# The result adds of the first ten expert tiles, cut into two half-row transfers

## The edit

For the first ten tiles the add is issued as two indirect DMAs, one for each half of the 1024 features. The output is seen as 2 KB half rows, so VectorE computes a second table of indices, 2 * idx + h. Each half has a semaphore of its own (`d_yh`) and waits for the same half of the tile before it only. The first whole add of sequence 0 after that waits for both halves of all ten tiles; a buffer `ysb` is free when both halves have landed.

```diff
+def whole(i):
+    return NTH[i] - (LEAD if ORDER[i][0] == 0 else 0)
...
+    idxh = place_at("idxh", [128, 2, LEAD], I32)
...
+            if n == 0:
+                v.wait_ge(v_rt, b + 76)
+                for h in range(2):
+                    v.tensor_scalar(idxh[:, h, :], idx[n][:, 0:LEAD], 2.0, float(h),
+                                    ALU.mult, ALU.add).then_inc(v_ih, 1)
+                v.wait_ge(v_ih, 2)
             v.tensor_copy(wsl[n], tab[:, NJ:2 * NJ]).then_inc(v_rt, 1)
...
-            if i >= NYS:
-                v.wait_ge(d_y[ORDER[i - NYS][0]], 16 * NTH[i - NYS])
+            if i >= NYS + LEAD:
+                v.wait_ge(d_y[ORDER[i - NYS][0]], 16 * whole(i - NYS))
+            elif i >= NYS:
+                for h in range(2):
+                    v.wait_ge(d_yh[h], 16 * (i - NYS + 1))
...
-            if NTH[i] > 1:
-                g.wait_ge(d_y[n], 16 * (NTH[i] - 1))
-            g.indirect_dma_start(dout[n], bass.IndirectOffsetOnAxis(idx[n][:, j:j + 1], 0),
-                                 ysb[i % NYS], None, compute_op=ALU.add).then_inc(d_y[n], 16)
+            at_rows = bass.IndirectOffsetOnAxis(idx[n][:, j:j + 1], 0)
+            if i < LEAD:
+                for h in range(2):
+                    if i:
+                        g.wait_ge(d_yh[h], 16 * i)
+                    g.indirect_dma_start(dout[n].rearrange("r (h f) -> (r h) f", h=2),
+                                         bass.IndirectOffsetOnAxis(idxh[:, h, j:j + 1], 0),
+                                         halves(ysb[i % NYS])[h], None,
+                                         compute_op=ALU.add).then_inc(d_yh[h], 16)
+                return
+            if n == 0 and whole(i) == 1:
+                for h in range(2):
+                    g.wait_ge(d_yh[h], 16 * LEAD)
+            elif whole(i) > 1:
+                g.wait_ge(d_y[n], 16 * (whole(i) - 1))
+            g.indirect_dma_start(dout[n], at_rows, ysb[i % NYS], None, compute_op=ALU.add).then_inc(d_y[n], 16)
```

More of the change, by code:

```diff
@@ L303, in build_program @@
     d_y = [sem(f"d_y{n}") for n in range(N_SEQ)]
+    d_yh = [sem(f"d_yh{h}") for h in range(2)]
     t_md = sem("t_md")
@@ L340, in build_program @@
     v_rt = sem("v_rt")
+    v_ih = sem("v_ih")
     v_y = sem("v_y")
@@ L1412, in pool @@
         for n in range(N_SEQ):
-            g.wait_ge(d_y[n], 16 * NJ)
+            g.wait_ge(d_y[n], 16 * (NJ - LEAD if n == 0 else NJ))
+        for h in range(2):
+            g.wait_ge(d_yh[h], 16 * LEAD)
     def sp(y):
@@ L1499, in sp @@
         for n in range(N_SEQ):
-            y.wait_ge(d_y[n], 16 * NJ)
+            y.wait_ge(d_y[n], 16 * (NJ - LEAD if n == 0 else NJ))
+        for h in range(2):
+            y.wait_ge(d_yh[h], 16 * LEAD)
     with nc.Block() as block:
```

## The computation

```python
h = _layernorm(x) * (1 + cb) + sb
...
comb = jnp.where(topk_mask, w / total, 0)           # 2 of 8 experts for each token
y = jnp.einsum('bsd,edf->bsef', h, expert_W) + expert_b
out = jnp.einsum('bsef,bse->bsf', y, comb) / 2
x = x + gb * out
```

## Baseline

| | before |
|---|---|
| median of 3 runs | 1061.77 us (1060.54 to 1063.81) |
| the profiled execution, time | 1064.41 us |
| the profiled execution, span of its slowest core | 1062.8 us |
| spans of the 8 cores | 1049.4 to 1062.8 us |
| PE busy, share of the span | 869.1 us, 82% |
| POOL busy, share of the span | 218.8 us, 21% |
| chain that ended last: DMA of the adds, share of the span | 26% |
| adds: issue of the first and of the last | 659.8 us, 1053.0 us |

### Its profile

One profiled execution on the slowest core, in us unless ns is written; L12 is line 12 of the kernel. 1 busy time (PEld: TensorE's weight loads), 2 busy tenths in 40 slices (PEclk: granted clock), 3 DMA queues, 4 the chain that ended last, 5 costly groups with the idle time before them and its releaser, 6 DMA issues.

```text
span 1062.8 us, 16635 instructions; the slowest of 8 cores (1049.4 to 1062.8 us)
## 1 busy us (share of the span) xinstructions
PE 869.1 (82%) x5168; PEld 424.6 (40%) x5264; DVE 442.8 (42%) x763; ACT 471.2 (44%) x998; POOL 218.8 (21%) x182
## 2 busy tenths in 40 slices
PE   3535478898999898899767845798999998999994
PEld 0112244455544443444335413443444443444441
DVE  1458877931214633433676434632222222222221
ACT  3112124442344544556422324264665665665562
POOL 0200000000000000000000201233555555455552
PEclk9767789999999999999888876799999999999997
DMA  9899722366483299654899792456998989898888
GB/s 268 183 233 216 150 93 88 113 110 91 78 136 64 28 213 229 213 179 160 181 233 237 187 267 44 78 98 125 188 161 157 169 158 185 165 167 159 155 166 129
DMA packets 58697, 166.14 MB, mean 156 GB/s; under 512 B 7660, under 2 KB 7660, under 8 KB 58616
## 3 DMA queue, kind: packets, MB, share of 16 engines
q0 software_dynamic: 35536, 95.01, 53.2%
q1 hardware_dynamic: 23080, 70.06, 20.3%
HBM read 131.06 MB, written 67.64 MB: 187 GB/s over the span
## 4 chain that ended last, share of the span: by engine, by line
DMA 42%; PE 31%; issue 11%; DVE 9%; ACT 3%; SPq 2%; POOL 1%; DVEq 0%; POOLq 0%; ACTq 0%; another core or an unknown queue 0%
DMA out<-ysb,idx 26%; DMA xo<-x 8%; PE psC L514 5%; PE psA L579 3%; DMA out<-xo 3%; PE psA L596 3%; PE psB L596 2%; DMA WM<-wmod 2%; PE psA L447 2%; DVE lnst L937 2%; PE psB L579 2%; DMA xb<-x 2%; DVE lnst L843 2%; PE psA L692 2%; SPq L1460 1%
## 5 line engine op out<-in xcount | busy, mean ns | idle before, releaser
L1365 POOL DMA_INDIRECT out<-ysb,idx x78 | 123.2, 1579 | 227.9 <-DMA out<-ysb,idx 127.0
L1330 ACT ACTIVATE hgT<-psC,shift,scale 128x128 bf16<-128x128 bf16 x312 | 113.3, 469 | 89.1 <-PE psC L672 89.1
L692 PE MATMUL psA<-EXP,hgT 128*128 x622 | 147.1, 391 | 4.6 <-issue 4.3
L1330 ACT ACTIVATE hgT<-psT,shift,scale 128x128 bf16<-128x128 bf16 x312 | 113.3, 468 | 82.3 <-PE psT L672 82.3
L692 PE MATMUL psB<-EXP,hgT 128*128 x586 | 136.4, 385 | 3.4 <-issue 1.5
L1127 DVE SCALAR_TENSOR_TENSOR ysb<-psA,wsl,gb 128x1024 f32<-128x1024 f32 x39 | 50.0, 1283 | 140.8 <-PE psA L697 133.0
L1127 DVE SCALAR_TENSOR_TENSOR ysb<-psB,wsl,gb 128x1024 f32<-128x1024 f32 x39 | 50.1, 1284 | 134.0 <-PE psB L697 120.7
L692 PEld LDWEIGHTS psA<-EXP,hgT 128*128 128x128 bf16 x624 | 61.4, 101 | 74.1 <-issue 13.2
L692 PEld LDWEIGHTS psB<-EXP,hgT 128*128 128x128 bf16 x624 | 60.5, 99 | 68.3 <-issue 5.7
L1351 POOL DMA_INDIRECT hg<-h2scr,idx x78 | 77.3, 991 | 23.8 <-issue 22.2
L1337 POOL DMA_DIRECT2D EXP<-expw x8 | 7.0, 884 | 294.7 <-remote 144.7
(11 more groups left out here) (228 smaller groups left out, 1277.3 us busy)
## 6 DMA issues: line engine op xcount, KB each, us to landing
xb<-x SPq DMA_DIRECT2D x32, 512.0 KB, 4.7
xo<-x SPq DMA_DIRECT2D x32, 512.0 KB, 6.9
EXP<-expw POOLq DMA_DIRECT2D x8, 2048.0 KB, 38.1
out<-xo SPq DMA_DIRECT2D x32, 512.0 KB, 9.0
WM<-wmod SPq DMA_DIRECT2D x16, 512.0 KB, 18.7
h2scr<-h2b SPq DMA_DIRECT2D x32, 256.0 KB, 8.7
WMB<-wmod POOLq DMA_DIRECT2D x2, 2048.0 KB, 30.9
WM<-wmod POOLq DMA_DIRECT2D x2, 2048.0 KB, 24.5
```

The lines of the kernel that those rows point to most:

```text
L692: t.matmul(halves(y)[h], hgT[i % 3][:, k, :], pieces[w][0], start=(k == 0), stop=False)
L1330: m = s.activation(hgT[i % 3][:, k, :], psH[i % 2][:, 128 * k:128 * k + 128], AF.Identity, bias=shift[:, k, n:n + 1], scale=scale[:, k, n: ...
L1365: g.indirect_dma_start(dout[n], bass.IndirectOffsetOnAxis(idx[n][:, j:j + 1], 0), ysb[i % NYS], None, compute_op=ALU.add).then_inc(d_y[n], 16)
```

## Expected

The lead was taken as bound by one chain of adds, each waiting for the last to land, not by TensorE or DMA engines. 7 times 1.5 is 10.5 us gained, less 1.5 us, giving 1053 us, range 1043 to 1062.

## Timing with the edit

Change in run time: -0.47%.

The change made the kernel faster by about half a per cent: 1058.18 us in the median of 21 runs (1052.11 to 1086.97), before 1063.07 us (21 runs, 1060.3 to 1068.6). The ratio is 0.9953, 95% interval 0.9938 to 0.9968, that is 3.4 to 6.6 us.

What follows compares the result with a forecast made beforehand.

Steps and rivals of the forecast that it cites:

- estimates of 4.5 to 5.5 us for the landing of a half and of 0.75 us for its issue: In the lead, tiles 0 to 9: each half moves half the bytes but keeps its start-up, against 6.2 to 7.2 us before.
- the two VectorE operations: Small added operations on VectorE, claimed to cost under 1 us, before the first gather is needed.
- 7 times 1.5 is 10.5 us: Gain in the lead: 5.9 us a tile in place of 7.45, over 7 tiles (tile 2 to tile 9).
- a start 10.5 us earlier goes through to the end: After the lead, adds of both sequences set the pace, about 4.7 us a tile; the gain stays, less 1.5 us.
- One tile costs TensorE about 4.6 us ..., so its tiles are waiting: In the lead, finished tiles were claimed to wait for adds, up to six result buffers; cost from the chain at 889 to 898.
- 5.9 us: Forecast time a tile in the lead with two chains of half adds, in place of 7.45 us.
- The old pace: Time a tile in the lead before the change: 7.45 us, from adds issued at 683.95 to 736.09 over 7 tiles.
- The rival, that rows of 2 KB land hardly sooner than rows of 4 KB: In the lead, both halves need 7.3 us or more behind each other; time about 1067 us; slower had chance 0.11.
- The doubled work of GpSimd: In the lead, two adds and a gather, about 5 us a tile; in the rival this delays gathers.

## Review

### Why the prediction had the way right and the size wrong

The main cause of the measured gain is the one forecast: ahead of the change, the first ten adds of sequence 0 were one chain, each waiting until the one before had landed, 7.2 us a tile, while the DMA engines were only 0.59 busy. With two half row adds that have chains of their own, a tile costs 6.1 us (42.7 us over the 7 tiles from 2 to 9), because a half lands in 5.0 us and the two run side by side. It is the overlap that does it: with both halves held to one chain, a tile cost 8.2 us and the kernel was 1.05% slower than before the change. And it is the landing of a half that sets the new pace from tile 5 on: with the right halves left out, tiles 5 to 9 took 22.9 us against 23.6 us, though GpSimd had half the adds to write. The estimates of 4.5 to 5.5 us for the landing of a half and of 0.75 us for its issue held (5.0 and 0.7 us), and the two VectorE operations took 0.25 us together.

What the prediction did not have is the way by which the gain reaches the end: through TensorE, which needs the gathers, and these stand behind the adds on GpSimd. The gather of tile 15 is issued behind the add of tile 9. The chain that ended last on core 6 before the change (start us, us, what) goes from the adds of tiles 8 and 9 to that gather, and from it to TensorE, which transposes tile 15 (`psC`) ahead of the matmuls of tile 14 (`psA`):

```profile
721.14 6.51 DMA out<-ysb,idx
728.43 0.39 POOL out L1365
730.30 6.80 DMA hg<-h2scr,idx
737.24 0.61 PE psC L672 x8
737.93 5.30 PE psA L692 x16
```

TensorE's timeline shows the wait of 3.97 us for it, and with the change, on the same core, none in the same place (no bracket, no idle time):

```profile
737.24 0.61 PE L672 MATMUL psC<-id,hg 128*128 128x128 bf16 x8 [3.97 <-DMA hg<-h2scr,idx]
```

```profile
729.73 0.62 PE L685 MATMUL psC<-id,hg 128*128 128x128 bf16 x8
730.18 3.62 PE L705 MATMUL psA<-EXP,hgT 128*128 x16
```

From 715 to 765 us TensorE waited 3.5 to 5.2 us for gathers on the cores before, and 0 to 1.3 us with the change. Behind the wait of 3.97 us the 16 matmuls of tile 14 took 5.30 us in place of 3.62: the granted clock was 0.50 (1.2 GHz) from 738.8 to 740.3 us and 1.00 (2.4 GHz) again from 741.8. In all, the results of tiles 10 to 15 took 29.6 us before and 23.2 us with the change. Five tiles at TensorE's own 4.53 us (0.55 + 3.45 + 0.53 in its chain) are 22.7 us, so about 7 us was all that could be won there, and 6.4 us were.

The prediction named 1053 us, 8.8 us under the 1061.77 us that it had for the kernel before; measured were 4.9 us (3.4 to 6.6) under 1063.07 us. The step that failed is the sum: "7 times 1.5 is 10.5 us" for the lead, with the claim that a start 10.5 us earlier goes through to the end. The adds of tile 10 and behind started only 4.8 us earlier, and in two kernels in which they started earlier still the results came no sooner. The lead's part, term by term:

- A term was left out, +3.0 us at the end of the lead. The sum counted the pace of one chain from tile 2 to tile 9 and took over the old step of 3.1 us to tile 10. But the right half of a tile is issued behind the left one, so tile 10 came 6.1 us after the left half of tile 9. With the right halves left out the step was 3.1 us again. With tile 10 issued ahead of the last right half it was 3.1 us too, but tile 11, which waits for that half, then came 12.8 us behind the left half of tile 9 in place of 9.3 us.
- "One tile costs TensorE about 4.6 us ..., so its tiles are waiting" was read from a late stretch. In tiles 2 to 5 results came only every 6.4 us, so there the adds could not go at 5.9 us. TensorE's chain of that time on core 6 with the change shows why (start us, us, what): a part of the other sequence's routing, `psG`, takes 1.94 us ahead of the expert's matmuls.

```profile
680.73 1.94 PE psG L652 x16
682.67 0.45 PE psC L685 x8
683.12 3.45 PE psA L705 x16
686.57 0.53 PE psA L710 x2
687.10 1.94 PE psG L652 x16
```

  0.45 + 3.45 + 0.53 + 1.94 is 6.37 us, the pace that was measured. It made the 7 tiles 1.4 us longer than the 41.3 us forecast. TensorE was busy 49.74 of the 52 us in the very row from which the idle DMA engines were read, and the results of tiles 2 to 10 took 42.0 us before and with the change.
- The old pace was taken from the slowest core, 7.45 us a tile; over the eight cores it is 7.2 us. That is 1.6 us over 7 tiles which were not there to be gained on most cores.

By these terms: 52.1 us of the old pace less 41.3 us gives 10.8 us (rounded to 10.5 in the forecast); less 1.6 us, less 1.4 us, less 3.0 us leaves 4.8 us, the difference in the trace.

That the earlier start goes through held for these 4.8 us: tile 10 to the last tile takes 314.0 us before, 313.6 us with the change and 314.1 us with one chain. By the traces it does not hold further. The five kernels (the three others than before and the change on another chip) show where it stops, by the time at which the gather of tile 15 was issued, counted from the result of tile 10, and what the results of tiles 10 to 15 took:

| | gather of tile 15 issued after | results of tiles 10 to 15 |
|---|---|---|
| both halves on one chain | 19.8 us | 38.0 us |
| before | 11.3 us | 29.6 us |
| the change | 6.4 us | 23.2 us |
| tile 10 ahead of the last right half | 3.2 us | 23.3 us |
| left halves alone | 2.8 us | 23.6 us |

The last two kernels add tile 10 another 3.1 and 3.8 us sooner than the change, and the results come no sooner: TensorE hardly waits there any more. (With the left halves alone the time was 0.9931 of that before, 0.9901 to 0.9960, the change 0.9953, so a gain of some us more is not excluded by the times.) So the 3.0 us of the first term explain when tile 10 is added; that they cost the kernel time is not shown. Behind tile 15 the results take 294 to 296 us in all five kernels, 281 us by TensorE's own pace for 62 tiles; there the adds run close behind the results and both stand in the chain that ended last, and which of them makes up the rest was not tested.

The rival, that rows of 2 KB land hardly sooner than rows of 4 KB, did not come: 5.0 us against 6.2 to 7.2 us. The doubled work of GpSimd (1.55 us for a half as for a whole add) did not make the gathers later either: that of tile 15 was issued 6.4 us after the result of tile 10, before 11.3 us.

### What to carry to other kernels

A chain of dependent transfers that leaves the DMA engines half idle can be cut along a dimension in which its parts don't depend on each other; what makes the gain is that each part waits for its own part only. Price such a change by the landing time of a part, by the rate at which the stage before delivers in that very stretch, and by the last part of the last transfer, which comes an issue or two later than the first. Then follow the saved time to the engine that needs it, here TensorE by way of the gathers behind the adds: no more can be won than that engine lost by the chain, however much sooner the transfers go.

### What the runs showed of the hardware

A half row add moves half the bytes, but its landing fell only from 6.2 to 7.2 us to 5.0 us (4.7 to 5.9 on an undisturbed core), so by this difference 2.8 to 3.8 us of it, an estimate from these two sizes, do not go with the bytes. The Trainium skill, page "DMA: Bandwidth & Descriptors", section "Anatomy of one DMA — SWDGE (gpsimd) path", fits a transfer issued by GpSimd as 2.0 us plus its bytes at 436 GB/s; an estimate by that page is 3.2 us for 512 KB and 2.6 us for 256 KB. The runs agree that a large part is fixed, but these adds into DRAM took about twice as long, and the half saved 1.2 to 2.2 us in place of 0.6 us.

GpSimd needed the same 1.55 us to write an add of 128 half rows as of 128 whole rows, and 1.0 us for a gather of 128 rows of 2 KB; so the cost did not go with the bytes of a row, and it differed between the two kinds of transfer. Cutting an add in two without the overlap therefore lost time, since the second half is issued 1.8 us behind the first and lands in the same 5 us: 8.2 us a tile in place of 7.2 us.

After TensorE had waited 3.97 us for a gather, its granted clock fell to 0.50 (1.2 GHz) between 738.8 and 740.3 us on core 6, and the 16 matmuls that began at 737.93 took 5.30 us; without such a wait, at 1.00 (2.4 GHz), they took 3.62 us.
